# A decoder layer on one core: first operands of two attentions loaded one phase earlier, row scaling moved from DVE to ACT

### What does this kernel compute?

```python
ctx = softmax(q k^T / sqrt(HD) * mod) v                  # 16 heads of 16: "narrow"
causal_ctx = _mha(x, x, ca_Win, ca_bin, ca_Wout, ca_bout, 4)   # 4 heads of 64: wide, first kind
ctx = ctx * (1.0 - CAUSAL_W) + causal_ctx * CAUSAL_W
meta_ctx = _mha(ctx, ctx, mc_Win, mc_bin, mc_Wout, mc_bout, 4) # 4 heads of 64: wide, second kind
ctx = ctx * (1.0 - META_W) + meta_ctx * META_W
x = _layernorm(x + ctx @ Wo + bo)
```

### Which lines change?

1. *First operands of the narrow attention.* `q`, `k` and `v` of slot 0 (`first`) are allocated outside of both phases. POOL fills their unused rows at the start of `input_projections`, ACT issues the nine loads there ahead of the last chunk, after the stores of the first seven chunks have been waited for. `attend_narrow` no longer fills or loads slot 0.
2. *First operands of the wide phase.* The tile `wpair` becomes `pair`, which lives through both phases and is slot 0 of `qs0` and `ks0`. POOL loads group 0's first operands into it at the end of its work in `attend_narrow`. SP's opening list in the wide phase is shorter, and ACT issues the loads of groups 1 and 2 within group 0. DVE makes the first half of the maxima ahead of its fills.
3. *Tables.* Most joint units move by a step, `value` goes in pairs; in norm groups `wide`, `mix`, `turn` and `query` come a step later, `out` goes in pairs, at 10 and 11. The reciprocals are made one step before a chunk begins, no longer two.
4. *Sums.* The load of the sums (`load_sums`) is cut out of `prepare` and goes ahead of the stores of the queries.
5. *Row scaling.* `slopes` starts one step after the last `out`, has three rounds instead of four and two more operations for `lean`, minus the mean times the slope (16 operations instead of 18). ACT scales the rows with `rstd` and `lean`, four steps after the last `out` and ahead of that step's exponentials.
6. *Weights of the norm stage.* POOL splits W0 and Y0 first and Q0 two steps later; `mix` waits for two splits fewer.
7. *Cross attention.* ACT issues the second group's loads only when the first group's have landed.

The core of the diff:

```diff
 def input_projections
+            pool.memset(first[0][4 * HD:].bitcast(F32), 0.0).then_inc(first_set, 1)
+            pool.memset(first[1][4 * HD:].bitcast(F32), 1.0).then_inc(first_set, 1)
...
-            for hf in range(CPB):
-                chunk(NCH - CPB + hf, hf, 1 - hf)
+            chunk(NCH - CPB, 0, 1)
+            for n in range(4):
+                act.wait_ge(part_out[n], 16 * (1 + CPB * NS // 4))
+            for n in range(2):
+                act.wait_ge(v_out[n], VS * 2)
+            load_narrow(act, scr, 0, first, first_in)
+            chunk(NCH - 1, 1, 0)
 def attend_narrow
-            load(0, 0)
             load(1, 1)
...
-            pool.memset(qs[ONE:LAST, 0].bitcast(F32), 0.0).then_inc(filled, 1)
...
+            load_wide_first(pool, scr, 0, pair[:, 0], pair[:, 1], pair_in)
 def wide_attentions
-        JOINT = dict(wide=(2, 2), narrow=(3, 3), mix=(5, 6), query=(9, 10, 11, 12), value=(13, 14, 15, 16))
-        NORM = dict(wide=(2, 2), mix=(5, 6), out=(9, 10, 11, 12), turn=(16, 17), query=(19, 20))
+        JOINT = dict(wide=(2, 2), narrow=(3, 3), mix=(6, 7), query=(10, 11, 12, 13), value=(14, 14, 15, 15))
+        NORM = dict(wide=(3, 3), mix=(6, 7), out=(10, 10, 11, 11), turn=(17, 18), query=(20, 21))
...
-        prepared = {begin(kind, c) - 2: (kind, c) for kind in ("joint", "norm") for c in range(NCH)}
+        prepared = {begin(kind, c) - 1: (kind, c) for kind in ("joint", "norm") for c in range(NCH)}
...
+                if 0 <= j + 1 < NCH:
+                    load_sums("joint", j + 1)
+                elif 0 <= o + 1 < NCH:
+                    load_sums("norm", o + 1)
                 if 0 <= j < NCH:
                     for n in range(4):
                         store_query("joint", j, n)
...
-                for _ in range(4):
+                for _ in range(3):
...
-                        split_weights(8 + n, raw_weights(3 * H), (W0, Q0)[n // KH], n % KH)
+                        split_weights(8 + n, raw_weights(3 * H), (W0, Y0)[n // KH], n % KH)
...
-                    pe.wait_ge(w_lo, 8 if kind == "joint" else 12)
+                    pe.wait_ge(w_lo, 8 if kind == "joint" else 10)
...
+            def normalise(c):
+                act.wait_ge(rstd_done, c + 1)
+                x1 = buffers("norm", c).x1
+                for n in range(NT):
+                    act.activation(x1[:, n], x1[:, n], ACT.Identity, bias=lean[:, n:n + 1], scale=rstd[:, n:n + 1]).then_inc(x1_done, 1)
...
+                for kind, what, c, n in at(x - 4):
+                    if what == "out" and n == NT - 1:
+                        normalise(c)
                 if x < STEPS:
                     for j in range(HP):
...
+                    if x == 1:
+                        loadv(act, 1)
-                    if G and s in (2, 4) and G + 1 < NGR:
+                    if s in (2, 4) and G + 1 < NGR:
                         load1(act, G + 1, s // 2 - 1)
-                    if G and G + 2 < NGR:
+                    if G + 2 < NGR:
 def attend_cross
+            act.wait_ge(loaded[0], 16 * LOADS)
             for n in range(LOADS):
                 load(act, 1, n)
```

More of the change, by code:

```diff
@@ L398, in attend_narrow @@
         NST = GH * NSTEP
-        qs, ks = k.sb("qs", [LAST, NG, GH, S], FR), k.sb("ks", [LAST, NG, GH, S], FR)
-        vs = k.sb("vs", [P, NG, KC, GH * AH])
+        tiles = [first] + [(k.sb(f"qs{n}", [P, GH, S], FR), k.sb(f"ks{n}", [P, GH, S], FR), k.sb(f"vs{n}", [P, KC, GH * AH]))
+                           for n in range(1, NG)]
+        qs, ks, vs = zip(*tiles)
         probs = k.sb("probs", [P, 2, GH, CH])
@@ L408, in attend_narrow @@
         pacc = k.ps("pacc", [P, CH])
-        filled, filled_first, mneg_set = k.sem("filled"), k.sem("filled_first"), k.sem("mneg_set")
-        loaded = [k.sem(f"loaded{n}") for n in range(NG)]
+        filled, mneg_set = k.sem("filled"), k.sem("mneg_set")
+        loaded = [first_in] + [k.sem(f"loaded{n}") for n in range(1, NG)]
         mrow_in = [[k.sem(f"mrow_in{n}{h}") for h in range(CPB)] for n in range(NG)]
@@ L906, in store, with load_sums @@
                 sp.dma_start(scr[m + "out"][g * P:(g + 1) * P, qh * CH:(qh + 1) * CH], ev[:, qh]).then_inc(ev_out[qh], 16)
+            def load_sums(kind, c):
+                b, hf = divmod(c, CPB)
+                tok = slice(hf * CH, (hf + 1) * CH)
+                last = NP * b + NP + (0 if kind == "joint" else NKIND)
+                sp.wait_ge(ev_out[hf], 48 * last)
+                sp.dma_start(den[:], scr[("c" if kind == "joint" else "m") + "den"][b * BH:(b + 1) * BH, tok]
+                             .rearrange("x (k n) -> x k n", n=ND)).then_inc(den_in, 16)
             def prepare(kind, c):
@@ L1158, in _ @@
                     u = buffers(kind, c)
-                    if what == "out" and n == NT - 1:
-                        slopes(c)
                     if what == "mix":
@@ L1175, in maxima @@
                 if n == 0:
-                    pe.wait_ge(loaded0[slot], 16 * MAX_LOADS * (G // SLOT + 1))
+                    if G == 0:
+                        pe.wait_ge(pair_in, 16 * MAX_LOADS)
+                    else:
+                        pe.wait_ge(loaded0[slot], 16 * MAX_LOADS * (G // SLOT + (slot > 0)))
                 q0 = (hq * NT + i) * P
@@ L1272, in glue @@
                     last.then_inc(pg_ready, 1)
+            for n in range(HALF):
+                maxima(0, n)
             pe.wait_ge(ones_set, 1)
@@ L1276, in _ @@
             pe.wait_ge(filled_k, 2)
-            for n in range(HALF):
-                maxima(0, n)
             for x in range(END):
@@ L1473, in reciprocals @@
                 dve.tensor_tensor(recip[:, 1], rden[:], recip[:, 0], ALU.subtract).then_inc(recip_lo, 1)
+            dve.memset(mneg[:], 0.0).then_inc(mneg_set, 1)
+            dve.wait_ge(mneg_set, 1)
+            for n in range(HALF):
+                maxima(0, n)
             dve.memset(ones[:], 1.0).then_inc(ones_set, 1)
-            dve.memset(mneg[:], 0.0).then_inc(mneg_set, 1)
             for slot in range(2):
@@ L1480, in _ @@
             dve.memset(sel[:].bitcast(F32), 0.0).then_inc(sel_set, 1)
-            dve.wait_ge(mneg_set, 1)
-            for n in range(HALF):
-                maxima(0, n)
             flat = x1[:].rearrange("p t h -> p (t h)")
@@ L1502, in _ @@
                         dve.tensor_tensor(u.cnb[:, n], u.c64[:, n], u.cna[:, n].bitcast(F32), ALU.subtract).then_inc(cnb_done, 1)
-                for kind, what, c, n in at(x - 3):
-                    if what == "out" and n == NT - 1:
-                        normalise(c)
                 if x == NSTEP // 2:
```

125 lines of the change are left out of this document (66 added, 59 removed).

### What does the profiler show before the change?

One profiled execution on the slowest core, in us unless ns is written; L12 is line 12 of the kernel. 1 busy time (PEld: TensorE's weight loads), 2 busy tenths in 40 slices (PEclk: granted clock), 3 DMA queues, 4 the chain that ended last, 5 costly groups with the idle time before them and its releaser, 6 DMA issues. The chain is left out here.

```text
span 3246.6 us, 45964 instructions
## 1 busy us (share of the span) xinstructions
PE 2773.0 (85%) x14080; PEld 1800.2 (55%) x14081; DVE 2078.6 (64%) x3082; ACT 1404.4 (43%) x2432; POOL 995.9 (31%) x978
## 2 busy tenths in 40 slices
PE   7959999999999689999998987459995453999996
PEld 6834445545454345656554544346663433888885
DVE  5558777777775478888877884446565831333337
ACT  3305666666666344444444443214442211233335
POOL 4565540000000154444454554430000135133322
PEclk9968999999999799999999998679997766999998
DMA  6899974535340455656554432355662232213424
GB/s 229 307 220 300 263 208 60 71 49 76 56 67 11 99 127 142 168 149 168 149 151 115 124 96 96 99 96 105 102 110 81 68 117 82 102 53 131 170 96 129
DMA packets 243973, 409.06 MB, mean 126 GB/s; under 512 B 38687, under 2 KB 139143, under 8 KB 242503
## 3 DMA queue, kind: packets, MB, share of 16 engines
q1 hardware_dynamic: 177127, 252.95, 30.4%
q10 hardware_dynamic: 42944, 74.60, 10.7%
q0 software_dynamic: 23712, 79.14, 7.3%
HBM read 231.46 MB, written 175.12 MB: 125 GB/s over the span
## 5 line engine op out<-in xcount | busy, mean ns | idle before, releaser
L624 DVE TENSOR_REDUCE an_m<-an_psm 128x1 f32<-128x1024 f32 x512 | 604.6, 1220 | 192.3 <-PE an_psm L548 191.0
L604 ACT ACTIVATE an_probs<-an_pst 128x512 f32<-128x512 f32 x1024 | 534.5, 605 | 259.0 <-PE an_pst L575 258.6
L1356 ACT ACTIVATE wj_probs<-wj_pst 128x512 f32<-128x512 f32 x512 | 302.4, 599 | 376.9 <-PE wj_pst L1208 363.0
L548 PE MATMUL an_psm<-an_ks,an_qs 127*128 127x512 f32 x1024 | 369.5, 445 | 38.8 <-POOL an_ks L499 31.1
L1087 POOL TENSOR_TENSOR wj_sums<-wj_sums,wj_probs 128x512 f32<-128x512 f32 x192 | 275.9, 1437 | 342.7 <-ACT wj_probs L1356 339.8
L575 PE MATMUL an_pst<-an_qs,an_ks 128*128 128x512 f32 x1024 | 339.1, 409 | 10.5 <-issue 5.9
L1383 DVE TENSOR_REDUCE wj_m<-wj_pm 128x1 f32<-128x512 f32 x512 | 325.3, 681 | 30.2 <-PE wj_pm L1183 29.9
L548 PEld LDWEIGHTS an_psm<-an_ks,an_qs 127*128 127x128 f32 x1024 | 180.6, 199 | 274.3 <-issue 205.1
L560 PE MATMUL an_pacc<-an_probs,an_vs 128*32 128x512 f32 x2048 | 273.3, 606 | 11.3 <-ACT an_probs L604 11.0
L575 PEld LDWEIGHTS an_pst<-an_qs,an_ks 128*128 128x128 f32 x1024 | 193.7, 190 | 122.9 <-ACT an_probs L604 69.2
L1197 PE MATMUL wj_pacc<-wj_probs,wj_vs 128*64 128x512 f32 x1024 | 251.2, 612 | 0.0
(11 more groups left out here) (396 smaller groups left out, 5501.1 us busy)
## 6 DMA issues: line engine op xcount, KB each, us to landing
ew_w<-scr_ws SPq DMA_DIRECT2D x10, 3072.0 KB, 13.6
scr_ws<-an_wpair POOLq DMA_DIRECT2D x27, 1024.0 KB, 6.4
an_qs<-scr_q SPq DMA_DIRECT2D x64, 256.0 KB
an_ks<-scr_k SPq DMA_DIRECT2D x64, 256.0 KB
ac_qs<-scr_xq ACTq DMA_DIRECT2D x60, 256.0 KB, 6.0
wj_qs<-scr_mq ACTq DMA_DIRECT2D x24, 512.0 KB, 5.1
wj_ks<-scr_mk ACTq DMA_DIRECT2D x24, 512.0 KB, 5.8
scr_xs<-an_blank POOLq DMA_DIRECT2D x18, 516.0 KB, 25.4
```

The lines of the kernel that those rows point to most:

```text
L548: last = pe.matmul(psm[:, n % 2, kh], qs[0:MROW, slot, j, q0:q0 + P], ks[0:MROW, slot, j, kh * CH:(kh + 1) * CH], start=True, stop=True)
L604: act.activation(probs[:, s % 2, j], pst[:, (GH * s + j) % RING], ACT.Exp, scale=HD ** -0.5).then_inc(exp_done, 1)
L624: dve.tensor_reduce(m1[:, hq, col:col + 1], psm[:, n % 2], AX.XY, ALU.max).then_inc(mx_done, 1)
L1356: act.activation(probs[:, x % RING, j], pst[:, j], ACT.Exp, scale=BHD ** -0.5).then_inc(exp_done, 1)
```

### How fast was the old version?

| | |
|---|---|
| runs | 3247.07, 3254.15, 3254.88 us; median 3254.15 |
| the profiled execution | 3248.44 us, its span 3246.6 us |
| PE busy | 2773.0 us, 85% of the span |
| DVE busy | 2078.6 us, 64% |
| ACT busy | 1404.4 us, 43% |
| POOL busy | 995.9 us, 31% |
| moved by DMA | 409.06 MB, 126 GB/s on average |

### What did the forecast say?

TensorE was taken as the bound inside wide-phase groups, with removable time where PE stands still. Seven terms summed to -90 us from 3248.4, giving 3158.4; half the distance to the median added gave 3161, range 3128 to 3200.

### What happened to the run time?

New time over old: 0.9768, so faster.

The changed kernel takes 3177.8 us (median of 9 runs, 3170.0 to 3190.2); the kernel before takes 3255.7 in the same comparison (10 runs, 3243.4 to 3263.7). The ratio is 0.9768, with a 95% interval of 0.9747 to 0.9788: 78 us less by the medians, some 75 by the ratio. The forecast was 3161, its range 3128 to 3200.

The account below looks back on a forecast made before the run.

Parts of the forecast that it names:

- (a): Start of the narrow attention: PE starts at the phase's begin, 24 us gained less 6 in the input phase; -18 us.
- the first rival: Slot 0's loads are only shifted: input phase grows by 16 to 20 us, total 3173 us; chance 0.19.
- 6: Price of slot 0's loads in the input phase: 4 us of transfer plus 2 for the last chunk's later stores.
- a sign of being wrong: Input phase: its last stores landing 15 us later was listed as showing the forecast wrong.
- My strict reading of it: Input phase: ACT's loads push SP's stores back by their own time; bound of 20 us added.
- (b): Start of the wide phase: PE's wait for its first operands goes; -12 us.
- (g): Start of the cross attention: with nine of 18 loads held back, PE starts earlier; -11 us.
- (c): First wide groups: weights of the joint stage no longer held behind other loads; -11 us.
- (d): Eight joint groups: later reciprocals bring 1.5 us of new wait each, less 0.6 idle time; +7 us.
- (e): Norm groups: waits for row normalisation and weights go, ACT's scaling delays exponentials by 2 us a group; -36 us.
- (f): Tail: chunk 6's turn waits less, the last sums load earlier, chunk 5's turn moves; -9 us.
- The rival on the slower side: Norm groups, steps 14 and 15: ACT blocks on the chain, PE drains; slower from 15 us a group; chance 0.02.

Follow-up runs that it names:

- The first run: Against the changed kernel, SP again loads slot 0 at the start of the narrow attention, early fills kept; ratio to the kernel before 0.9792.
- the run that was to show it: Against the changed kernel, DVE's reciprocals for the narrow attention moved from the first wide group's last four steps to the second's steps 4 to 7; ratio 0.9759.
- the two runs together: Against the changed kernel, joint groups' load of the sums put behind all four query stores, ratio 0.9752; then behind only the first store, ratio 0.9729.

### Why was the prediction right or wrong?

The time lies in the range, 17 us above the forecast. Steps a, c, d and e together came out 29 us worse than forecast, b, f and g 6 better. The profiled execution came out 30 us above its own forecast of 3158.4; that the median lies closer is luck, as that execution stands 11 above it.

**(a)** is the step that failed by most, and the failure is the first rival, which I gave 19 in 100. The sentence that failed is "6": I priced the loads by a mixed rate of 293 GB/s against the engines' free share and added 2 for late stores. Of the 24 us at the phase's start all went; the input phase grew by 16 (14.6 in the second profile), which I had named as a sign of being wrong, and the stretch moved 243 GB/s and not 293. I had asked whether ACT's issues would be held; it was SP's that were, two stores for 9.33 and 4.86 us, and through the buffers behind the stores DVE, POOL, ACT and PE. The Trainium skill ("DMA: Bandwidth & Descriptors", section "Issuing engines are not separate DMA queues") says that transfers started by different engines run on the same 16 DMA engines and interleave. The trace agrees: ACT's loads took their time from SP's stores, at a share of 1.04. My strict reading of it, that the loads push the stores back by their own time, came near for the burst (16 us, where it gave 20) and not for two loads at a time (3 us): in small pieces most of the same bytes fit beside the stores.

**(b)** and **(g)** came as worked out, within 0.4 and 1.9 us, and the run without the cross attention's wait shows (g) by itself; no run takes (b) back, so its cause is read from the rows alone. (a) read the earlier trace rows as fills and loads that both had to land. The first run shows that the loads by themselves hold PE to 217.12.

**(c)** gained 6.4 of 11, or 3 to 8.5 over the profiles whose groups 0 and 1 are the changed kernel's. The held issue and POOL's 20.64 us of the earlier trace rows went (POOL still waits 6.54, which PE does not feel). I had costed the cover wrong: beside the wait for the weights, DVE had 45.5 us of its own work in that group, as this row of the kernel before shows (columns as in the earlier trace rows):

```profile
1110.50:1168.50 58.00, 47.51 (x173) 24.64 (x172) 45.52 (x78) 19.33 (x33) 21.96 (x25) 0.88 0.63 141
```

Group 0 fell from 58.1 to 48.4 us, and group 1 rose from 42.7 to 45.9. With the wait gone, DVE is busy 45.14 of 48.40 us and PE waits for maxima (2.39 at 1141.91). That DVE is the bound now is argued from these rows; the run that was to show it could not tell.

**(d)** had the right sign, and its size within 5 us, by luck: the reason was wrong. PE's wait for the reciprocals was at most 0.34 us (0.75 in the second profile) and not 1.5. The sentence that failed is "nothing else of SP gets in the way except the maxima's stores": I had looked at what the later reciprocals delay, and not at what stands behind the new place of the load of the sums. It is the fourth part of the change that costs here, in the four odd groups, and the third part (reciprocals later) that makes the early load necessary, as the two runs together show.

**(e)**: the mechanism and the size per group were right in groups 11 to 15: 5.1 us gained in each on average, forecast 7.6 less 2, and the new wait for ACT is 2.45. Its inside was not: ACT waits 2.41 for a chain that I had ending in time (its 16 operations took 5.28 us and not 4.8; the rest of the delay is open), and part of the scaling is hidden. What failed is the first norm group, 8 forecast and 1.0 measured. The 6.32 us for the weights are gone from there, but POOL still splits in that group (busy 37.68 us), and PE now waits 1.34, 2.65 and 1.06 for DVE's and POOL's results, besides the 2.7 for ACT. That POOL's splitting delays these results is how I read the rows; no run moves it.

**(f)** was under-sized: the turn of chunk 6 waits 1.53 us and not 10.38. The term that was too small is the 3.5 for this turn, which I had put on the engine that scales (5.44 us on DVE beside POOL's large additions against 2.4 on ACT) and on two operations fewer: it measured 8.85. The run with the scaling back on DVE shows that the engine is the smaller part, as there DVE needs 2.32 us:

```profile
1997.85 2.32 DVE L1501 TENSOR_SCALAR wj_x<-wj_x,wj_mv,wj_rstd 128x256 f32<-128x256 f32 x4
2000.32 0.63 PE L1308 MATMUL wj_pg<-all_ident,wj_x 128*128 128x128 f32 x4 [3.11 <-DVE wj_x L1501]
```

With ACT (2.09 us, from 1989.12) the turn waits 1.6 us less. The other 7 came without the move to ACT, so from the new tables and the earlier chain: POOL's chain, from 1984.00, now runs in good part beside 4.58 us of PE's products, from 1985.23. What each of the two is worth no run shows. The rival on the slower side has its place, ahead of step 15, but PE loses 2.45 us there, far below 15.

### What carries over to other kernels?

A load that is moved into an earlier phase must be priced there by what it does to the queue of stores that it joins: look for held issues, and send it in pieces of the size that the stretch has room for. When a wait is put earlier in an in-order list, go through everything that stands behind it up to the next engine that reuses a buffer; a single store ahead of the wait can be enough. And when a long stall is removed, add up the other engines' work in the same stretch first: what they did under its cover can be the new bound.

### What did the runs show of the hardware?

Nine loads in a burst, eight of them in rows of 4 KB, beside the input phase's stores: the DMA engines moved 243 GB/s between 162 and 193, at a share of 1.04, where they had moved 288 at 0.84, and two stores of another engine's queue were held for 9.33 and 4.86 us at their issue. With the same loads two by two they moved 317 to 332 GB/s from 103 to 193, at 1.00 to 1.06, and no issue was held for more than 2.88 us. ACT scales 128 x 256 values with a scale and a bias per row in 587 to 606 ns, also beside an addition of POOL (1989.15); DVE's scaling took between 400 and 2424 ns for the same size before the change, the longest beside a two-input addition of POOL (from 2042.66).
